# VectorE's per-tile node work in the edge loops of a two-layer graph network, cut into pieces and placed ahead of VectorE's waits

## The diff under test

On VectorE `tile_moments` is cut in two, `tile_variance` and `tile_root`, and the node steps are now pieces inside the edge turns. Heads go to turn 6 ahead of the wait for the spread maxima; the variance to turn 7 ahead of the wait for the transposed scores; the root and the normalization to turn 7 ahead of the wait for the spread maxima. The output's sum stands in turn 4 and its variance, root and normalization in turn 5, in the same places. The steps of TensorE and ScalarE that use them move by up to a turn, with `tile_turn` going into the next iteration, and one PSUM region moves to the other bank. In layer 1 the normalization is moved to turn 1 of the next iteration.

```diff
-        p_nr = banks[0:TN, 6, 384:384 + HID]
+        p_nr = banks[0:TN, 7, 384:384 + HID]
...
-        def tile_moments(dve, v, s_step, base, k):
+        def tile_variance(dve, v, s_step, base):
+            var, root = t_mv[0:TN, 1:2], t_root[0:TN, 0:1]
             nc.vector.bn_stats(t_st[0:TN, :], v).then_inc(s_step, 1)
...
+        def tile_root(dve, s_step, base):
+            var, root, part_root = t_mv[0:TN, 1:2], t_root[0:TN, 0:1], t_root[0:TN, 1:2]
+            dve.wait_ge(s_step, base + 6)
             for i, scaled in enumerate((var, t_root[0:TN, 3:4])):
...
         def tile_turn(pe, t):
             pe.wait_ge(s_nh, t + 1)
+            pe.wait_ge(s_nrc, t + 1)
...
# TensorE, layer 0
             def nodes(it, off, new, old):
+                if old and off == 0:
+                    tile_turn(pe, it - 2)
+                if old and off == 1:
+                    tile_first(pe, it - 2)
+                if old and off == 3:
+                    tile_second(pe, it - 2)
+                if old and off == 5:
+                    tile_turn_output(pe, it - 2)
                 if new and off == 5:
                     tile_heads(pe, it - 1)
-                if old and off == 7:
-                    pe.wait_ge(s_nxc, it - 1)
-                if new and off == 7:
-                    tile_turn(pe, it - 1)
-                if old and off == 7:
+                if old and off == 6:
                     tile_target(pe, it - 2)
-                if old and off == 0:
-                    tile_first(pe, it - 2)
-                if old and off == 2:
-                    tile_second(pe, it - 2)
-                if old and off == 4:
-                    tile_turn_output(pe, it - 2)
...
# VectorE, layer 0
-            def turn(it, off, b, last=False):
+            def turn(it, off, b, last=False, new=False, old=False):
                 mask_scores(it, off)
                 b += bases_of(nc.vector, at(it, off - 2 + len(b)), (3 if last else 4) - len(b))
+                if new and off == 7:
+                    tile_join_variance(dve, it - 1)
+                if old and off == 5:
+                    tile_output_variance(dve, it - 2)
                 column_maxima(it, off)
...
                 if not last:
                     mark_others(it, off + 1, b[3])
+                if new and off == 6:
+                    tile_join_heads(dve, it - 1)
+                if new and off == 7:
+                    tile_join_normalize(dve, it - 1)
+                if old and off == 4:
+                    tile_output_sum(dve, it - 2)
+                if old and off == 5:
+                    tile_output_normalize(dve, it - 2)
                 new_maxima(it, off, b[2])
                 return b[1:]
-
-            def nodes(it, off, new, old):
-                if new and off == 6:
-                    tile_join(dve, it - 1)
-                if old and off == 3:
-                    tile_output(dve, it - 2)
...
# VectorE, layer 1
                 add_sums(it, off - 1, b[0])
-                if first and update and off == RING:
-                    update_output(dve, it - 1)
+                if old and off == 1:
+                    update_normalize(dve, it - 2)
+                if new and off == RING:
+                    update_sum(dve, it - 1)
```

More of the change, by code:

```diff
@@ L462, in tile_heads @@
             last.then_inc(s_no, 1)
-        def tile_moments(dve, v, s_step, base, k):
+        def tile_variance(dve, v, s_step, base):
+            var, root = t_mv[0:TN, 1:2], t_root[0:TN, 0:1]
             nc.vector.bn_stats(t_st[0:TN, :], v).then_inc(s_step, 1)
-            dve.wait_ge(s_step, base + k + 1)
+            dve.wait_ge(s_step, base + 1)
             nc.vector.sem_inc(s_stats, 1)
             nc.vector.bn_aggr(t_mv[0:TN, :], t_st[0:TN, :]).then_inc(s_step, 1)
-            dve.wait_ge(s_step, base + k + 2)
-            var, root, part_root = t_mv[0:TN, 1:2], t_root[0:TN, 0:1], t_root[0:TN, 1:2]
+            dve.wait_ge(s_step, base + 2)
             nc.vector.tensor_scalar(var, var, EPS, 1.0 / 16, ALU.add, ALU.mult).then_inc(s_step, 1)
-            dve.wait_ge(s_step, base + k + 3)
+            dve.wait_ge(s_step, base + 3)
             nc.vector.tensor_scalar(root.bitcast(I32), var.bitcast(I32), 1, None,
@@ L477, in tile_moments @@
             nc.vector.tensor_scalar(t_root[0:TN, 3:4], var, 4.0, None, ALU.mult).then_inc(s_step, 1)
-            dve.wait_ge(s_step, base + k + 4)
+            dve.wait_ge(s_step, base + 4)
             nc.vector.tensor_scalar(root.bitcast(I32), root.bitcast(I32), float(ROOT_GUESS), None,
                                     ALU.add).then_inc(s_step, 1)
-            dve.wait_ge(s_step, base + k + 6)
+        def tile_root(dve, s_step, base):
+            var, root, part_root = t_mv[0:TN, 1:2], t_root[0:TN, 0:1], t_root[0:TN, 1:2]
+            dve.wait_ge(s_step, base + 6)
             for i, scaled in enumerate((var, t_root[0:TN, 3:4])):
                 nc.vector.reciprocal(part_root, root).then_inc(s_step, 1)
-                dve.wait_ge(s_step, base + k + 7 + 2 * i)
+                dve.wait_ge(s_step, base + 7 + 2 * i)
                 nc.vector.scalar_tensor_tensor(out=root, in0=part_root, scalar=scaled, in1=root, op0=ALU.mult,
                                                op1=ALU.add).then_inc(s_step, 1)
-                dve.wait_ge(s_step, base + k + 8 + 2 * i)
+                dve.wait_ge(s_step, base + 8 + 2 * i)
             nc.vector.reciprocal(t_root[0:TN, 2:3], root).then_inc(s_step, 1)
-            dve.wait_ge(s_step, base + k + 11)
+            dve.wait_ge(s_step, base + 11)
         def tile_normalize(to, v):
@@ L494, in tile_join, with tile_join_heads @@
         def tile_join(dve, t):
+            tile_join_heads(dve, t)
+            tile_join_variance(dve, t)
+            tile_join_normalize(dve, t)
+        def tile_join_heads(dve, t):
             n = NODE_STEPS * t
@@ L507, in tile_join, with tile_join_variance, tile_join_normalize @@
                 dve.wait_ge(s_nd, n + 4 + h)
-            tile_moments(dve, t_res[0:TN, :], s_nd, n, 5)
+        def tile_join_variance(dve, t):
+            tile_variance(dve, t_res[0:TN, :], s_nd, NODE_STEPS * t + 5)
+        def tile_join_normalize(dve, t):
+            tile_root(dve, s_nd, NODE_STEPS * t + 5)
             tile_normalize(t_h[0:TN, 0:D], t_res[0:TN, :]).then_inc(s_nh, 1)
@@ L532, in tile_output, with tile_output_sum @@
         def tile_output(dve, t):
+            tile_output_sum(dve, t)
+            tile_output_variance(dve, t)
+            tile_output_normalize(dve, t)
+        def tile_output_sum(dve, t):
             n = NODE_STEPS * t
@@ L537, in tile_output, with tile_output_variance, tile_output_normalize @@
             dve.wait_ge(s_nd, n + JOIN_STEPS + 1)
-            tile_moments(dve, t_y[0:TN, :], s_nd, n, JOIN_STEPS + 1)
+        def tile_output_variance(dve, t):
+            tile_variance(dve, t_y[0:TN, :], s_nd, NODE_STEPS * t + JOIN_STEPS + 1)
+        def tile_output_normalize(dve, t):
+            tile_root(dve, s_nd, NODE_STEPS * t + JOIN_STEPS + 1)
             tile_normalize(t_x1[0:TN, 0:D], t_y[0:TN, :]).then_inc(s_nx, 1)
@@ L713, in first_edges_tensor @@
             if first:
-                nodes(STEPS, 2, False, True)
+                nodes(STEPS, 1, False, True)
+                nodes(STEPS, 3, False, True)
             window_sums(STEPS, 1)
             if first:
-                nodes(STEPS, 4, False, True)
-                nodes(STEPS, 7, False, True)
+                nodes(STEPS, 5, False, True)
+                nodes(STEPS, 6, False, True)
         def first_edges_scalar(act, r, first):
@@ L731, in nodes @@
             def nodes(it, off, new, old):
-                if old and off == 0:
+                if old and off == 1:
                     tile_turned(act, it - 2)
-                if old and off == 1:
+                if old and off == 2:
                     tile_gelu(act, it - 2)
-                if old and off == 4:
-                    store_tile(act, it - 2)
                 if new and off == 4:
                     tile_sums(act, it - 1, False)
-                if old and off == 5:
+                if old and off == 6:
+                    store_tile(act, it - 2)
                     tile_turned_output(act, it - 2)
@@ L767, in first_edges_scalar @@
                         nodes(it, off, True, True)
-            if first:
-                nodes(STEPS, 0, False, True)
             weights(STEPS, 0)
@@ L774, in first_edges_scalar @@
             if first:
-                store_tile(act, STEPS - 2)
-                nodes(STEPS, 5, False, True)
+                nodes(STEPS, 2, False, True)
+                nodes(STEPS, 6, False, True)
                 nodes(STEPS, 7, False, True)
@@ L878, in later @@
                 for off in range(2, RING + 2):
-                    b = turn(it, off, b, last=end and off == RING + 1)
-                    if first:
-                        nodes(it, off, True, old)
```

(20 more changed lines are left out.)

## What the kernel has to compute

```python
# layer 0
h = _layernorm(x, ln1_g, ln1_b)
q, k, v = h @ Wq + bq, h @ Wk + bk, h @ Wv + bv       # 2 heads of 64
e = edge_attr @ We
alpha = sum(q[tgt] * (k[src] + e), -1) / sqrt(C)
ex = exp(alpha - segment_max(alpha, tgt)[tgt])
a = ex / (segment_sum(ex, tgt)[tgt] + 1e-08)
out = segment_sum(a[:, :, None] * (v[src] + e), tgt).reshape(n, HC) @ Wp + bp + x
x = _layernorm(x + out + gelu(_layernorm(out, ln2_g, ln2_b) @ W1 + b1) @ W2 + b2)
# layer 1
messages = relu(concat([x[row], x[col], edge_features]) @ mW1 + mb1) @ mW2 + mb2
aggregated = segment_sum(messages, col)
x = _layernorm(x + relu(concat([x, aggregated]) @ uW1 + ub1) @ uW2 + ub2)
```

## Where the time went without the edit

| | before |
|---|---|
| median of three runs | 2161.77 us (2153.76 to 2161.83) |
| profiled execution, its own time | 2157.22 us |
| span of its trace | 2155.3 us |
| PE busy | 1684.9 us (78%) |
| POOL busy | 1541.8 us (72%) |
| DVE busy | 1015.9 us (47%) |
| ACT busy | 438.9 us (20%) |

### One profiled run, no edit

How to read it: one execution, slowest core, us unless ns; L and a number is a source line. 1 busy time by engine, 2 the same in 40 slices (tenths; PEclk the granted TensorE clock), 3 DMA queues, 4 the chain that set the end, 5 groups by cost and what they waited for, 6 DMA issues and landing times. The chain is left out here.

```text
span 2155.3 us, 42223 instructions
## 1 busy us (share of the span) xinstructions
PE 1684.9 (78%) x10678; PEld 1534.3 (71%) x10679; DVE 1015.9 (47%) x4060; ACT 438.9 (20%) x864; POOL 1541.8 (72%) x1630
## 2 busy tenths in 40 slices
PE   5887877887788787788738787887887887878886
PEld 2786877787787777777726676776776776777775
DVE  5666666666666666666641223223223223232222
ACT  3322322232232222223211111111111111111111
POOL 5677777777777777777617777777777777777774
PEclk9996556556555555555556767767767777776777
DMA  3222222222222222222212222222222222222221
GB/s 74 39 41 42 42 42 43 42 40 42 42 41 41 40 41 41 43 39 42 35 24 42 45 43 44 45 43 44 45 44 43 45 44 45 45 44 43 44 43 24
DMA packets 410382, 91.11 MB, mean 42 GB/s; under 512 B 373500, under 2 KB 384385, under 8 KB 410342
## 3 DMA queue, kind: packets, MB, share of 16 engines
q0 software_dynamic: 51712, 53.06, 12.9%
q1 hardware_dynamic: 347970, 34.24, 11.8%
q10 hardware_dynamic: 10660, 3.38, 0.6%
HBM read 86.43 MB, written 4.04 MB: 42 GB/s over the span
## 5 line engine op out<-in xcount | busy, mean ns | idle before, releaser
L426 POOL DMA_INDIRECT z<-source_rows,idx x1616 | 1533.5, 949 | 589.6 <-issue 488.1
L1382 DVE COPY zT<-banks 128x512 f32<-128x512 f32 x202 | 139.7, 692 | 731.1 <-PE banks L1277 617.5
L1277 PE MATMUL banks<-ident,z 128*128 128x128 f32 x808 | 259.7, 372 | 209.1 <-DMA z<-source_rows,idx 133.1
L613 PE MATMUL banks<-queryT,zT 97*128 x1616 | 419.2, 363 | 2.8 <-issue 2.8
L613 PEld LDWEIGHTS banks<-queryT,zT 97*128 97x128 f32 x1616 | 415.9, 322 | 4.7 <-issue 3.4
L1277 PEld LDWEIGHTS banks<-ident,z 128*128 128x128 f32 x808 | 179.3, 240 | 234.8 <-issue 138.0
L1304 PEld LDWEIGHTS banks<-z,hid 128*128 128x128 f32 x1616 | 302.1, 260 | 22.3 <-ACT hid L1344 4.6
L1304 PE MATMUL banks<-z,hid 128*128 128x32 f32 x1616 | 316.1, 308 | 2.3 <-ACT hid L1344 0.7
L1286 PE MATMUL banks<-Wg,zT 128*128 128x128 f32 x1616 | 309.5, 351 | 0.0
L1344 ACT ACTIVATE hid<-banks 128x512 f32<-128x512 f32 x202 | 120.6, 597 | 899.8 <-PE banks L1286 892.1
L603 PE MATMUL banks<-ident,z 128*128 128x128 f32 x808 | 288.0, 408 | 2.3 <-issue 2.3
(11 more groups left out here) (169 smaller groups left out, 1541.2 us busy)
## 6 DMA issues: line engine op xcount, KB each, us to landing
z<-in_edge_attr_dram SPq DMA_DIRECT2D x404, 64.0 KB, 2.3
z<-source_rows,idx POOLq DMA_INDIRECT x1616
idx<-in_src_dram SPq DMA_DIRECT2D x404, 2.0 KB
tgt<-in_dst_dram SPq DMA_DIRECT2D x404, 2.0 KB
Wg<-target_rows SPq DMA_DIRECT2D x202, 16.0 KB
target_rows<-tile_targets ACTq DMA_DIRECT2D x25, 62.5 KB
source_rows<-X ACTq DMA_DIRECT2D x24, 31.2 KB
out_dram<-tile_out ACTq DMA_DIRECT2D x24, 31.2 KB
```

Source lines behind the costliest of these rows:

```text
L426: nc.gpsimd.indirect_dma_start(z[:, s, j, 0:D], None, table[:, :], bass.IndirectOffsetOnAxis(ap=idx[:, s, j:j + 1].bitcast(U32), axis=0)). ...
L613: last = nc.tensor.matmul(p_s[:, :, 0, j, :], zT[0:ZF, off % 2, j * P:(j + 1) * P], queryT[0:ZF, :, bass.ds(base, W)], start=True, stop=True)
L1277: last = nc.tensor.transpose(p_zt[:, off % 2, j * P:(j + 1) * P], z[:, s, j, :], ident[:, :])
L1382: nc.vector.tensor_copy(zT[:, off % 2, :], p_zt[:, off % 2, :]).then_inc(s_ztc2, 1)
```

## Measured

New time over old: 0.9847, so faster.

| | before | after |
|---|---|---|
| median | 2161.24 us (4 runs, 2153.76 to 2161.83) | 2128.22 us (4 runs, 2127.28 to 2128.90) |
| profiled execution / its span | 2157.22 / 2155.3 us | 2128.22 / 2126.3 us |
| PE busy | 1684.9 us | 1717.5 us |
| DVE busy | 1015.9 us | 1000.5 us |

The ratio is 0.9847 with a 95% interval of 0.9821 to 0.9873, so the kernel is about 33 us or 1.5% faster; the two profiled executions differ by 29.0 us.

What follows compares the result with a forecast made beforehand. Layer 0's loop was taken as bound by TensorE's stalls for VectorE's folded maxima, with GpSimd's gathers behind, layer 1 by gathers. 28 + 14 - 2 = 40 us, from 2162 to 2122 us, range 2108 to 2144.

Steps and rivals of the forecast that it cites:

- The limit behind the stalls: Layer 0's loop: GpSimd's gathers need 40.0 us per iteration against 41.2 now, so the loop ends up at their pace.
- Gathers 28 us earlier: End of layer 0's gathers: up to 32 us earlier once TensorE stops being the limit, taken as 28.
- TensorE's lag at the end 14 us shorter: Layer 0's end: TensorE's last window sum comes 13 us behind the last gather instead of 27, another 14 us.
- The node steps at the loop's end 2 us longer: End of layer 0's loop: node steps strung out by one more hand-over, about 2 us back.
- Layer 1 unchanged: Second loop: bound by gathers, waiting only for issue on GpSimd, 0.3 us per gather; its VectorE pieces buy nothing.
- The reason given for the smaller stalls: Layer 0, VectorE: part of the pieces' work falls into time it waited for TensorE, the rest spreads over two turns.
- Stalls for the folded maxima falling from 6.7 to 3.5 us per iteration: Layer 0, TensorE: an iteration's two stalls for VectorE's folded maxima fall from 6.7 to about 3.5 us.

## Afterwards

### Why the prediction was right on the time, and which steps of it were off

The kernel went from 2161 to 2128 us, a gain of 33 us where 40 were forecast. The main cause, measured: layer 0's edge loop was held by TensorE, which stood still 204.6 us at the transpose of the folded maxima (167.7 us for VectorE, 36.9 us at its loop head). With the node steps of VectorE (the join and the output step of a tile) moved this is 61.1 us, and the loop is held by GpSimd's gathers, one per 1.25 us, 40 us per iteration. The proof is the kernel pair with a quarter of layer 0's gathers left out: the kernel before did not change (ratio 0.9992), the changed one fell from 2128 to 2060 us.

- **The limit behind the stalls: right.** The prediction said that GpSimd needs 40.0 us per iteration where 41.2 were taken, and that the gain is cut off there. In the changed trace the last gather of layer 0 starts at 1045.3 us against 1068.0, its waits for indices fell from 32.0 to 5.8 us, and TensorE waits 68.0 us for gathered rows. By the Trainium skill, "Perfetto Trace Analysis", section What "DMA-bound" means, an issuing engine's track that is solid with transfers means that descriptor generation is the limit, not the moving of data. The trace agrees in so far as GpSimd's gathers follow each other with 0.3 us between them and the DMA engines are busy at a share of only 0.26.
- **Gathers 28 us earlier: 22.7 measured.** 5.8 us of the index waits stayed, 5.5 of them in one wait, and a part of what looked like an index wait is the 0.3 us that stands before any gather.
- **TensorE's lag at the end 14 us shorter: 10.6 measured** (26.8 to 16.2 us from the last gather to the last window sum). **The node steps at the loop's end 2 us longer: 0.4 measured.**
- **Layer 1 unchanged: right for the gathers, a small miss for the end.** Its gathers took 1010.7 and 1009.6 us, and layer 1's part of the change alone gave a ratio of 1.0004. But the stretch behind the last gather was 5.0 us longer, with the last groups at 1.2 GHz where they had 2.4 GHz before. In other kernels of this case it is 23.5 to 29.0 us with no relation to the change.
- **The reason given for the smaller stalls: wrong.** The prediction took it that work in smaller pieces, ahead of the waits, falls into time in which VectorE waited anyway. Blocks left whole and behind their waits, but moved from turns 6 and 3 to turns 7 and 5 with the other engines' steps, gave the same time (2129.23 us, ratio 0.9855), and blocks placed ahead of the wait in their old turns gave 0.9973. So the forecast came near in part by luck: its change also moved the blocks to other turns, and that was enough to bring the loop down to the gathers' pace, which the prediction had right. What the move does per iteration, read from the traces: the join's stall (4.6 us, or 3.4 us where TensorE's turn ahead of it ran at 1.2 GHz) and the loop head's 1.5 us become one of 3.3 us, and the output step's 2.7 us become 1.5 us, because TensorE's node products now stand in it. With the join alone put back in turn 6 the ratio was 0.9890 and an iteration took 40.6 us, where it took 41.5 before; with both moved and the gathers lighter it took 38.7. Cutting and placing do shorten the stalls, which shows only without the gathers' limit: 2096 us with whole blocks, 2060 us with the pieces, three gathers of four in both.
- **Stalls for the folded maxima falling from 6.7 to 3.5 us per iteration: too small a fall.** They held TensorE up 11.4 us in all, 0.5 us per iteration. The loop head's idle time, which the prediction left out, grew from 36.9 to 49.7 us. With three gathers of four the two are 17.6 and 49.6 us, so the waits for rows did not hide any large stall. The miss did not reach the time, because the gathers cut the gain off.

Where did the rest of the 143.5 us taken off this one transpose go? In layer 0's loop 68.0 us went into waits for rows and 27.8 us into slower matmuls: TensorE was busy 849.5 us for the 4688 matmuls that took 821.7 us before, at a granted clock of 0.52 in the loop's middle against 0.55. Another 14 us went for the most part into new short waits of the moved node steps, 8.4 us of them at one product of `tile_target`. What is left is the 33.3 us by which the loop became shorter.

By the Trainium skill, "TensorE: Matmul & The Clock Gate", section What's actually happening, the engine is throttled by default and activity releases it. From kernel to kernel the traces do not bear that out, and they decide: in 300 to 500 us the kernel before did 915 matmuls at 0.55, the changed one 940 at 0.52, and the changed one with three gathers of four 1000 at 0.50.

What stays open: what sets the granted clock of a turn. No run set the clock apart from the placement, and no run here shows why turns were fast in some iterations of the kernel before and slow in others. The output step's move was also not run without the other engines' moves, since its input depends on them, nor were cutting and placing run apart with lighter gathers.

### What to carry to other kernels

Before you judge a removed stall, find the engine that would set the pace next, and price the gain against its rate: here 143.5 us less of stalls at one transpose of TensorE gave 33 us, because the gathers allow one group per 5 us. When a long block must stand in an in-order engine's loop, look first at which turn it is in: next to a moment when its consumer stands still anyway (a loop head), or where the consumer has work of its own that waits for the same block, it cost less here than elsewhere, and no cutting was needed for that. A part that shows no gain under one limit may still be worth 1.9% once that limit is lifted, so test it with the limiting work made lighter.

### What the runs showed of the hardware that I had not expected

- The granted clock changed within an iteration. In the kernel before it was 0.50 over 527.5 to 534.5 us, in which TensorE was busy for all 7.00 us after a stall of 2.7 us, then 1.00 from about 534.6 us, and 0.50 again from about 541.4 us, near the end of the join's stall of 4.63 us. So it lay at 0.89 over a stretch in which TensorE was busy 0.36 of 5 us.
- A fast turn ahead of a block of VectorE mostly makes the wait longer. In the kernel before the turn took about 2.3 us at 2.4 GHz with 4.63 us of stall behind it, and 4.02 us at 1.2 GHz with 3.4 us: of 1.7 us won in the turn, 0.4 us were left.
- TensorE stood idle at its loop head for 1.5 us per iteration in the kernel before and for 2.1 us in the changed one, with no other engine named as what ended it.
